# First layer of a four-layer block: the input normalisation moves to ScalarE, the sums of absolute weights partly to Pool

**Profiler page.** One profiled execution on the slowest core, in us unless ns is written; L12 is line 12 of the kernel. 1 busy time (PEld: TensorE's weight loads), 2 busy tenths in 40 slices (PEclk: granted clock), 3 DMA queues, 4 the chain that ended last, 5 costly groups with the idle time before them and its releaser, 6 DMA issues.

```text
span 701.6 us, 12083 instructions
## 1 busy us (share of the span) xinstructions
PE 662.1 (94%) x4441; PEld 386.4 (55%) x4441; DVE 576.5 (82%) x775; ACT 392.6 (56%) x729; POOL 210.7 (30%) x212
## 2 busy tenths in 40 slices
PE   2896999999999999999999999999999999997986
PEld 1685888787888886443333333333333333444764
DVE  6899777616876788969999999999999999682885
ACT  2342332202332133248888888888888888766442
POOL 2534233102320122511204141140414112063596
PEclk9999999999999999969999999999999999999988
DMA  8811633302200034411122121201112110000011
GB/s 294 185 31 54 168 106 113 87 1 75 76 1 0 1 100 121 99 46 47 43 62 55 32 49 32 50 18 40 30 33 48 32 45 6 10 25 9 1 46 75
DMA packets 24366, 41.13 MB, mean 59 GB/s; under 512 B 8160, under 2 KB 9504, under 8 KB 23800
## 3 DMA queue, kind: packets, MB, share of 16 engines
q1 hardware_dynamic: 24312, 40.40, 21.4%
HBM read 25.42 MB, written 2.22 MB: 39 GB/s over the span
## 4 chain that ended last, share of the span: by engine, by line
PE 72%; DVE 14%; issue 6%; ACT 4%; POOL 3%; DMA 1%; POOLq 0%; DVEq 0%; ACTq 0%
PE PS L1601 22%; PE PS L1616 20%; PE PS L1445 5%; PE PS L1447 5%; PE PS L1446 5%; PE PS L1582 4%; PE PS L1552 3%; DVE sb_XN L1031 2%; ACT sb_PR L910 2%; PE PS L1629 2%; PE PS L1570 1%; DVE sb_N L1076 1%; DVE sb_HF L1129 1%; DVE sb_UU L1123 1%; ACT sb_HH L785 1%
## 5 line engine op out<-in xcount | busy, mean ns | idle before, releaser
L1209 DVE TENSOR_REDUCE sb_MX<-PS 128x1 f32<-128x1024 f32 x256 | 305.3, 1220 | 18.7 <-PE PS L1582 14.9
L910 ACT ACTIVATE sb_PR<-PS 128x512 f32<-128x512 f32 x512 | 275.6, 600 | 56.3 <-PE PS L1601 37.3
L1582 PE MATMUL PS<-sb_KS,sb_QS 48*128 48x512 f32 x448 | 167.3, 448 | 0.0
L1616 PE MATMUL PS<-sb_PR,sb_VS 128*32 128x256 f32 (+1 forms) x1856 | 160.2, 417 | 0.1
L1601 PE MATMUL PS<-sb_QS,sb_KS 50*128 50x512 f32 x448 | 156.8, 444 | 1.1 <-ACT sb_PR L910 0.7
L1601 PEld LDWEIGHTS PS<-sb_QS,sb_KS 50*128 50x128 f32 x448 | 65.7, 184 | 89.0 <-ACT sb_PR L910 67.8
L1616 PEld LDWEIGHTS PS<-sb_PR,sb_VS 128*32 128x32 f32 x1856 | 36.6, 108 | 78.5 <-issue 51.6
L1445 PE MATMUL PS<-sb_XNH,sb_WH 128*128 128x512 f32 x176 | 69.5, 395 | 2.5 <-DVE sb_XNL L1041 1.6
L1582 PEld LDWEIGHTS PS<-sb_KS,sb_QS 48*128 48x128 f32 x448 | 67.5, 184 | 3.2 <-DVE sb_MX L1209 3.0
L1446 PE MATMUL PS<-sb_XNL,sb_WH 128*128 128x512 f32 x176 | 69.2, 393 | 0.0
L1447 PE MATMUL PS<-sb_XNH,sb_WL 128*128 128x512 f32 x176 | 69.1, 392 | 0.0
(11 more groups left out here) (199 smaller groups left out, 999.9 us busy)
## 6 DMA issues: line engine op xcount, KB each, us to landing
sb_QS<-sb_QP SPq DMA_DIRECT2D x96, 64.0 KB, 2.3
sb_P<-in_p SPq DMA_DIRECT2D x22, 256.0 KB, 2.8
sb_S<-in_s SPq DMA_DIRECT2D x22, 256.0 KB, 4.0
sb_KS<-sb_KP SPq DMA_DIRECT2D x48, 64.0 KB, 2.5
sb_S<-in_s SPq DMA_DIRECT2D x44, 64.0 KB, 2.4
sb_X<-in_x SPq DMA_DIRECT2D x4, 512.0 KB, 8.9
out<-sb_ZO SPq DMA_DIRECT2D x8, 256.0 KB, 2.0
sb_NUM<-sb_OT SPq DMA_DIRECT2D x60, 32.0 KB
```

The source lines that it names most:

```text
L910: act.activation(PR[:, s % 2, j], PS[:, key_bank(key_turn(U, s, j))], ACT.Exp, scale=float(HD) ** -0.5).then_inc(sem("exp_done"), 1)
L1209: dve.tensor_reduce(MX[:, par, i % LANES, i // LANES:i // LANES + 1], PS[:, b:b + 2], mybir.AxisListType.XY, ALU.max).then_inc(sem("max_do ...
L1582: ins = pe.matmul(PS[:, b + c], QS[at:at + SROWS, slot, j, P * qt:P * qt + P], keys(n // MAXT if isinstance(n, int) else None, g)[at:at + ...
L1616: ins = pe.matmul(PS[at:at + 32, 6, qs], VS[:, par, s], PR[:, s % 2, j, qs], start=(s == 0 and b == 0), stop=(s == TT - 1 and b == blocks ...
```

**Timings so far.**

| what | value |
|---|---|
| median of 3 runs | 704.18 us |
| profiled execution, its own time | 703.36 us |
| span of its profile | 701.6 us |
| PE busy | 662.1 us, 94% |
| VectorE busy | 576.5 us, 82% |
| ScalarE busy | 392.6 us, 56% |
| Pool busy | 210.7 us, 30% |
| granted PE clock, mean | 0.98 of full |

**Reference program.**

```python
x = x + _L0_attn_ref(_layernorm(x), mask, weight, bias)    # masked linear layer, 512 to 512
x = x + _L0_ffn_ref(_layernorm(x), w1, s1, w2, s2, w3, s3) # gated layer, 4-bit weights, 512 to 1376 to 512
x = x + _L1_attn_ref(_layernorm(x), ...)                   # attention, 32 heads; weights are signs
x = x + _L1_ffn_ref(_layernorm(x), ...)                    # 8 experts, weights are signs

def bitnet_linear(x, weight, scale_param):                 # query, key, value and output of attention
    s = jnp.maximum(jnp.mean(jnp.abs(weight), axis=1), 1e-08)
    y = jnp.einsum('bsi,oi->bso', x, jnp.sign(weight / s[:, None]))
    return y * (s * scale_param)[None, None, :]
```

**Modification.** ScalarE normalises tiles 2 to 7 of the first layer, as scale times x plus a shift; Pool computes the shift -mean/std. Pool computes 1/std of tiles 2 to 7 in two pieces, the first between the low parts of the first weight. Pool adds pieces of absolute weights to each other (tiles 1, 2, 3 and 6), so PE sums two pieces instead of six: one at tile 5 and one in the second layer. The transposes of tiles 6 and 7 for the second layer both move into the second layer's first block, and their 1/std comes behind Pool's split of the first weight. The rest of the diff renumbers semaphore counts.

```diff
 # Pool
+            def shift(sl, n):
+                pool.wait_ge(sem("rstd_done"), n)
+                pool.tensor_tensor(NMR[:, sl], MV[:, sl, 0], RSTD[:, sl], ALU.mult).then_inc(sem("nmr_done"), 1)
+                pool.wait_ge(sem("nmr_done"), 2 * n - 3)
+                pool.tensor_scalar(NMR[:, sl], NMR[:, sl], -1.0, 0.0, ALU.mult, ALU.add).then_inc(sem("nmr_done"), 1)
             for k in range(KT):
                 pool.wait_ge(sem("w0h_done"), k + 1)
                 pool.tensor_tensor(W0L[:, k], W0[:, k], f32(W0H[:, k]), ALU.subtract).then_inc(sem("w0l_done"), 1)
-            rstd(slice(2, TT), 2)
+                if k == 1:
+                    rstd(slice(2, QT), 2)
+                    shift(slice(2, QT), 2)
+            rstd(slice(QT, TT), 3)
+            shift(slice(QT, TT), 3)
...
             for t in range(TT):
-                if t == TT - 1:
-                    low13(0, 0)
-                pool.wait_ge(sem("xn_done"), seq[(1, t)] + 1)
+                if t < 2:
+                    pool.wait_ge(sem("xn_done"), t + 1)
+                else:
+                    pool.wait_ge(sem("xn1_done"), 2 * (t - 1))
                 pool.tensor_tensor(X[:, t], X[:, t], BIAS0[:], ALU.add).then_inc(sem("bias_done"), 1)
-                rstd(slice(t, t + 1), 3 + t)
+                if t < TT - 2:
+                    rstd(slice(t, t + 1), 4 + t)
+                if t in (1, 2, 3, 6):
+                    n = min(t, 5)
+                    pool.wait_ge(sem("abs_done"), n + 1)
+                    at = 0 if n < 4 else 1
+                    pool.tensor_tensor(ABS[:, at], ABS[:, at], ABS[:, 1 - at], ALU.add).then_inc(sem("abs_used"), 1)
+            low13(0, 0)
+            rstd(slice(TT - 2, TT - 1), 4 + TT - 2)
+            rstd(slice(TT - 1, TT), 4 + TT - 1)
 # ScalarE
+            def normalise(n, t):
+                act.wait_ge(sem("nmr_done"), 2 if t < QT else 4)
+                if n >= 3:
+                    act.wait_ge(sem("tr_done"), n - 2)
...
+                for C in range(2):
+                    act.activation(dst[:, C], src[:, C], ACT.Identity, bias=NMR[:, t:t + 1],
+                                   scale=RSTD[:, t:t + 1]).then_inc(sem("xn1_done"), 1)
...
+            normalise(seq[(1, 2)], 2)
-            for t in range(TT):
+            for t in range(TT - 1):
                 if t >= 1:
                     high(seq[(2, t - 1)])
                 if t + 2 < TT:
                     high(seq[(1, t + 2)])
+                if t + 3 < TT:
+                    normalise(seq[(1, t + 3)], t + 3)
                 if t < 6:
...
-                    src, mag = RAW[:, t % 2], ABS[:, t % 2]
+                    src, mag = RAW[:, t % 2], ABS[:, 1 if 1 <= t < 5 else 0]
...
-                    if t >= 2:
+                    if 2 <= t < 5:
                         act.wait_ge(sem("abs_used"), t - 1)
+                    if t == 5:
+                        act.wait_ge(sem("abso_sums"), 1)
                     act.activation(mag, src, ACT.Abs).then_inc(sem("abs_done"), 1)
                 if t == TT - 2:
                     w_high(0, 0, True)
+            high(seq[(2, TT - 2)])
+            high(seq[(2, TT - 1)])
             w_high(1, 1, True)
-            high(seq[(2, TT - 1)])
 # VectorE
-            stats(2, TT)
+            stats(2, QT)
+            stats(QT, TT)
             for t in range(TT):
-                if t + 2 < TT:
-                    normalise(seq[(1, t + 2)], t + 2, 2)
                 dve.wait_ge(sem("y0_done"), t + 1)
                 dve.wait_ge(sem("bias_done"), t + 1)
                 dve.tensor_tensor(X[:, t], PS[:, 2 + t % 2], X[:, t], ALU.add).then_inc(sem("resid_done"), 1)
                 residual_stats(t, t)
-                if t >= 1:
+                if 1 <= t < TT - 1:
                     low(seq[(2, t - 1)])
                 if t + 2 < TT:
                     low(seq[(1, t + 2)])
-                normalise(seq[(2, t)], t, 3 + t)
+                if t < TT - 2:
+                    normalise(seq[(2, t)], t, 4 + t)
                 if t == TT - 3:
                     unpack13(0, 0, True)
+            for t in range(TT - 2, TT):
+                normalise(seq[(2, t)], t, 4 + t)
             unpack13(1, 1, False)
+            for t in range(TT - 2, TT):
+                low(seq[(2, t)])
             unpack2(0, 0, True)
-            low(seq[(2, TT - 1)])
 # PE, first layer
-                if t >= 1:
+                if 1 <= t < TT - 1:
                     transpose(seq[(2, t - 1)])
                 if t + 2 < TT:
                     transpose(seq[(1, t + 2)])
...
-                if 1 <= t < 7:
-                    n = t - 1
-                    pe.wait_ge(sem("abs_done"), n + 1)
-                    a = ABS[:, n % 2]
-                    ...
-                    ins.then_inc(sem("abs_used"), 1)
+                if t == 5:
+                    pe.wait_ge(sem("abs_used"), 3)
+                    for T in range(4):
+                        ins = pe.matmul(PS[:, 5, T:T + 1], ABS[:, 0, P * T:P * T + P], ONES[:, 0:1],
+                                        start=(T == 0), stop=True, skip_group_check=True)
+                    ins.then_inc(sem("abso_sums"), 1)
+            def kv_sums():
+                pe.wait_ge(sem("abs_used"), 4)
+                for kk in range(2):
+                    b = ABS[:, 1, 2 * P * kk:2 * P * kk + 2 * P]
+                    pe.matmul(PS[:, 5, 4:5], b[:, 0:P], ONES[:, 0:1], start=False, stop=(kk == 1), skip_group_check=True)
+                    ins = pe.matmul(PS[:, 4, 0:P], ONES[:], b[:, P:2 * P], start=(kk == 0), stop=(kk == 1))
+                ins.then_inc(sem("abso_sums"), 1)
 # PE, second layer
                             if n == 0 and w == 1:
+                                transpose(seq[(2, TT - 2)])
                                 transpose(seq[(2, TT - 1)])
+                                kv_sums()
```

More of the change, by code:

```diff
@@ L539, in _ @@
             for t in range(TT):
-                rstd(slice(t, t + 1), 3 + TT + t)
+                rstd(slice(t, t + 1), 4 + TT + t)
             def rest(u, y, dst):
@@ L600, in next_q @@
                 pool.tensor_copy(YC[:], YQ[:, i]).then_inc(sem("yc_done"), 1)
-                pool.wait_ge(sem("yc_done"), i * 2 - 1)
+                pool.wait_ge(sem("yc_done"), i * 3 - 2)
                 pool.sem_inc(sem("yc_done"), 1)
@@ L608, in next_q @@
                 pool.wait_ge(sem("finite_done"), i * 2 + len(EARLY))
-                pool.sem_inc(sem("qp_free"), 1)
+                pool.sem_inc(sem("yc_done"), 1)
                 pool.tensor_copy(QP[:, 0], YC[:]).then_inc(sem("part_hi"), 1)
@@ L656, in norm4 @@
             def norm4(t):
-                rstd(slice(t, t + 1), 3 + 2 * TT + t)
+                rstd(slice(t, t + 1), 4 + 2 * TT + t)
                 if t >= QT:
-                    pool.wait_ge(sem("rstd_done"), 3 + 2 * TT + t)
+                    pool.wait_ge(sem("rstd_done"), 4 + 2 * TT + t)
                     pool.tensor_scalar(NMR[:, t:t + 1], MV[:, t, 0:1], RSTD[:, t:t + 1], -1.0, ALU.mult,
@@ L741, in w_high @@
                     sem("wh_done"), 1)
+            def normalise(n, t):
+                act.wait_ge(sem("nmr_done"), 2 if t < QT else 4)
+                if n >= 3:
+                    act.wait_ge(sem("tr_done"), n - 2)
+                src = X[:, t].rearrange("p (C c h j) -> p C h c j", C=2, c=2, h=2)
+                dst = XN[:, n % 3].rearrange("p (C h c j) -> p C h c j", C=2, c=2, h=2)
+                for C in range(2):
+                    act.activation(dst[:, C], src[:, C], ACT.Identity, bias=NMR[:, t:t + 1],
+                                   scale=RSTD[:, t:t + 1]).then_inc(sem("xn1_done"), 1)
             high(0)
@@ L854, in _ @@
             maxima(0, 0)
-            act.wait_ge(sem("abso_sums"), 1)
+            act.wait_ge(sem("abso_sums"), 3)
             act.activation(SOB[:], PS[:, 6], ACT.Copy, scale=1.0 / DIM).then_inc(sem("sob_means"), 1)
@@ L893, in normal_x @@
             def normal_x(t):
-                act.wait_ge(sem("nmr_done"), t - QT + 1)
+                act.wait_ge(sem("nmr_done"), 4 + t - QT + 1)
                 act.wait_ge(sem("te_done"), t - 1)
@@ L1103, in _ @@
                     low(seq[(1, t + 2)])
-                normalise(seq[(2, t)], t, 3 + t)
+                if t < TT - 2:
+                    normalise(seq[(2, t)], t, 4 + t)
                 if t == TT - 3:
                     unpack13(0, 0, True)
+            for t in range(TT - 2, TT):
+                normalise(seq[(2, t)], t, 4 + t)
             unpack13(1, 1, False)
+            for t in range(TT - 2, TT):
+                low(seq[(2, t)])
             unpack2(0, 0, True)
-            low(seq[(2, TT - 1)])
-            dve.wait_ge(sem("abs_used"), 6)
+            dve.wait_ge(sem("abso_sums"), 2)
             dve.tensor_scalar(SQK[:], PS[:, 5, 0:5], 1.0 / DIM, 1e-8, ALU.mult, ALU.max).then_inc(sem("sc_done"), 1)
@@ L1162, in _ @@
```

(10 more changed lines are left out.)

**Forecast.** VectorE seemed to pace the first layer at 4.74 us a tile, with Pool joining the loop at 4.99 us. Terms +0.9 + 0.75 - 1.4 + 2.0 - 3.5 + 1.2 summed to about zero: 703.3 us, range 698.5 to 708.

**Outcome.** The edit cost 0.93% of the run time.

| what | before | after |
|---|---|---|
| median (4 runs each) | 703.64 us | 710.87 us |
| ratio, 95% interval | | 1.0093 (1.0054 to 1.0132) |
| span of the profile | 701.6 us | 708.9 us |
| VectorE busy | 576.5 us | 571.6 us |
| ScalarE busy | 392.6 us | 398.2 us |

The change made the kernel slower by 0.9% (the quotient of the two medians alone is 1.0103). VectorE did lose work, and the time still went up. Both traces have the same landmarks; the table says how much later each comes after the change.

A forecast was written before the change was run, and what follows sets the result against it.

The forecast's parts named there:

- The loop of Pool: First layer, tiles 1, 2 and 3: 3.70 us plus a 1.29 us addition make 4.99 us, each 0.25 us slower than now.
- 0.65 us won: First layer's tiles: 0.75 us lost to Pool's loop in three tiles against 1.4 us won, 0.70 us on each of two.
- Pool's 1/std and shifts ahead of the first bias: Start of the kernel: Pool's split 1/std and shifts stand in front of the first bias, 0.9 us lost.
- The three operations in a row on Pool ahead of the first unpacking: After tile 5: bias, add and bias stand in a row, so the first unpacking slips by about 2.0 us.
- PE no longer waits there for tile 6: Before the second layer: Pool's weight split and PE no longer wait as before; about 3.5 us back.
- The transposes and sums that PE now does inside the second layer: Second layer: one transpose and the key-value sums now done there by PE cost 1.2 us.
- PE's slow clock after that wait: After PE's wait for tile 6: the slow clock, 0.63 us a matmul, may shrink, making a small gain likelier than a loss.
- The way to be slower that was named: First-layer loop: PE, idle a microsecond in each of three tiles, gets the lower clock, about 712 us; slower overall: chance 0.07.

**Why the prediction was wrong: the additions also wait, and the loop waits with them.**

The prediction was no change (703.3 us, range 698.5 to 708); measured were 710.87 us, 0.9% slower than the kernel before.

**The main cause.** Pool adds pieces of absolute weights between a tile's 1/std and the next tile's bias, in the loop that every tile goes through (bias, residual add, statistics, 1/std). The additions wait there for ScalarE, and the bias behind them waits along. With the additions alone moved behind the next bias, and all else of the change kept, tiles 2, 3 and 4 followed at 4.1 us each in place of 6.75, 5.05 and 7.55 us, the second layer began 7.0 us earlier (56.69 against 63.67 us), attention 4.3 us earlier, and the kernel took 703.24 us; another 3.4 us of the difference stand in the last attention unit (below). With the additions left out and PE summing as before it took 703.89 us. With the additions put alone into the kernel before it took 708.73 us; there Pool waited little (0.95 us in three tiles), and the additions cost time by holding VectorE's normalising halves, some 1.3 us longer in each of these tiles.

**The loop of Pool was right, its wait was missing.** The prediction added up 3.70 us from a residual add to the end of the next bias and 1.29 us for the addition, 4.99 us a tile. Where the addition found its data ready the distance was 5.05 us. The step that failed is the price of the addition in this loop: the prediction charged its length in all three tiles and put the wait for its input at nothing. At tile 1 Pool idled 1.65 us and at tile 3 2.45 us until ScalarE had the absolute values, 4.10 us together; ScalarE now normalises a tile (1.09 us) ahead of the signs (0.57 us) and the absolute values. For tiles 1 to 5 together the prediction had 0.65 us won; 3.84 us were lost (5.07 less the 1.23 us of the start). That is 4.49 us worse, and the two waits make up 4.10 of them. With ScalarE's absolute values put ahead of its normalisation the waits were 0.66 and 0.62 us, the three distances fell from 19.35 to 16.77 us together and the kernel took 706.49 us.

**The first of these waits fed the second.** At tile 2 addition and bias run back to back on Pool (37.68 to 40.21 us). VectorE's pair of halves, issued at 38.19 us, took 2.17 us; a pair with Pool idle took 0.73 us. The first half ended at 39.09 us, 0.14 us after the addition, the second at 40.36 us, 0.15 us after the bias: each was held behind one operation of Pool. That agrees with the Trainium skill, SBUF — State Buffer, section Who interferes with whom: VectorE, in the two-port modes that a tensor_scalar like these halves can enter, and GpSimd take turns on one shared pair of ports, and whichever issues second is blocked for the other's whole instruction. PE waited 4.28 us for that pair and came back at half clock, 1.2 GHz, so eight transposes took 1.97 us against 1.03 us at 46.35 us, and ScalarE's next absolute values came late by PE's wait and by this. With the absolute values put first, the pair took 2.17 us again, but with the first wait at 0.66 us PE waited only 2.50 us and kept the full clock, and the second wait fell by 1.83 us, more than the 1.09 us of normalisation that was taken out of its way.

**Terms that held.** Pool's 1/std and shifts ahead of the first bias put the start 1.23 us late (predicted 0.9). The three operations in a row on Pool ahead of the first unpacking put the residual add of tile 6 another 2.05 us later (predicted 2.0). Of that, 2.98 us came back up to the first product of the second layer, since PE no longer waits there for tile 6 (predicted 3.5). The transposes and sums that PE now does inside the second layer took 1.69 us in place of 0.36 us for the transposes before, so 1.33 us more (predicted 1.2). The prediction also said, without a price, that PE's slow clock after that wait may shrink: the first 12 products of the second layer took 2.86 us in place of 4.42 us.

**The way to be slower that was named.** The prediction gave about 712 us if PE, idle in each of three tiles, were granted the lower clock in the loop. It was, once, for tile 4, but as a link of the wait above, so that the nearness of 712 to the measured 710.87 us is in part luck: with the additions moved PE waited 0.25 to 0.26 us at each of these tiles, kept the full clock, and the distances stayed at 4.1 us.

**A part that no step foresaw.** Only 3.5 us of the loss reach attention. Another 3.4 us come in the last attention unit, where the same 146 matmuls take 28.92 us at a mean clock of 0.76 against 25.54 us at 1.00. The changed code alone is not what does it: with the additions left out, and most of the change kept, the stretch also took 28.85 us; with the additions moved 25.54 us; and the kernel before, put late by a longer computation ahead of the second layer, took 27.31 us. What decides the clock there stays open. It is not simply how late the stretch is reached: the two long ones begin at 618.35 and 624.40 us, the two short ones at 620.10 and 620.86 us. So part of the measured 0.9% is no property of the change that one could have summed from the rows. How often each length occurs can't be told from one trace per kernel; the four runs of the changed kernel lie between 710.63 and 711.2 us with a mean clock of 0.966 to 0.968, which fits the long one in all of them, while 31 runs of the kernel before lie between 700.62 and 708.29 us with mean clocks from 0.987 down to 0.965.

**What to carry to other kernels.**

Work for an idle engine is free only where its queue has nothing behind it that others wait for: read what the engine does next and who waits for that, and price the wait for the new work's input as well as its duration. Ahead of the bias the same additions brought the second layer's first product 7 us later than behind it; behind it the kernel took 703.24 us, against 703.89 us with no additions on Pool. And when an engine is taken off the critical path, look which engine comes next before counting the gain: with ScalarE's normalisation but without the additions, tiles followed every 4.5 to 4.9 us, set by PE, in place of 4.74 us, and no gain could be told from noise.

**What was not expected of the hardware.**

PE's clock answers differently to the same work. In the last attention unit the kernel before and the kernel after had the same matmuls and the same idle time up to the moment at which the clock of one fell: the first 80 matmuls of the stretch each begin 3.52 to 3.54 us later in the kernel after. PE's row by stretches of 4 us, kernel before (stretch, length, PE busy, granted clock, DMA share, GB/s):

```profile
632.00:636.00 4.00, 2.84 (x27) 1.00 0.12 37
636.00:640.00 4.00, 2.56 (x22) 1.00 0.01 2
640.00:644.00 4.00, 3.16 (x24) 1.00 0.00 0
```

and the kernel after, in the three stretches 4 us later:

```profile
636.00:640.00 4.00, 2.84 (x25) 0.89 0.09 33
640.00:644.00 4.00, 4.00 (x19) 0.50 0.00 0
644.00:648.00 4.00, 3.56 (x20) 0.50 0.00 0
```

PE was busy 2.84 of 4 us in the first row of both; one kept 2.4 GHz, the other fell to 1.2 GHz for some 13 us. The fall began in an idle gap of 1.16 us, which the first kernel has too. In the same way PE began the second layer at full clock after a wait of 3.12 us in the kernel after and at half clock after 3.11 us in the kernel with the additions moved. The Trainium skill, TensorE: Matmul & The Clock Gate, section What's actually happening, says that the gate's measure of activity runs freely and does not start with the kernel; the traces are in line with that, as equal work at another time met another clock, but none of them shows the measure itself. A difference of half a per cent between two kernels of this kind may be such a meeting: the kernel before alone spread from 700.62 to 708.29 us over 31 runs, at mean clocks of 0.965 to 0.987.
